# Start of an attention and experts kernel: identity and w1 loaded in pieces, the norm of tile 0 on VectorE, the first product waiting by 128 channels

## What was changed

The load of the identity is issued ahead of that of w1, and w1 is loaded as two pieces of 128 channels with a semaphore each. The norm of tile 0 is computed by VectorE, as (x - mean) times the inverse root, with the mean from its own moments and the inverse root as soon as GpSimd has it; tile 1 stays on ScalarE with scale and shift. On ScalarE the rounding of the first chunk of w1 stands ahead of the two of x, and that of the second behind them; on VectorE the first chunk's lower part is computed behind the norm and ahead of those of x, the second's behind them, ahead of the moments of tile 1. The first product of q and k waits for the operands of each chunk ahead of that chunk's matmuls, not for both chunks at once, and two dummy matmuls, not three, stand ahead of it (each written as one matmul of 512 columns).

```diff
--- before.py
+++ after.py
@@ -271,11 +271,12 @@
         eng.wait_ge(sem, n)
 
 
-def three_products(pe, out, lhs_hi, lhs_lo, rhs_hi, rhs_lo, chunks):
+def three_products(pe, out, lhs_hi, lhs_lo, rhs_hi, rhs_lo, chunks, ready=lambda c: None):
 
     pairs = [(lhs_hi, rhs_hi), (lhs_hi, rhs_lo), (lhs_lo, rhs_hi)]
     last = None
     for c in range(chunks):
+        ready(c)
         for n, (a, b) in enumerate(pairs):
             last = pe.matmul(out, a(c), b(c), start=(c == 0 and n == 0), stop=(c == chunks - 1 and n == 2))
     return last
@@ -454,8 +455,9 @@
 
         s_x = [sem(f"x_loaded{t}") for t in ("0a", "0b", "1")]
         s_bv = sem("b1_of_v_loaded")
-        s_id, s_w1, s_b1, s_mask, s_eb = (sem(n) for n in (
-            "ident_loaded", "w1_loaded", "b1_loaded", "masks_loaded", "expert_bias_loaded"))
+        s_w1 = [sem(f"w1_loaded{c}") for c in range(KC)]
+        s_id, s_b1, s_mask, s_eb = (sem(n) for n in (
+            "ident_loaded", "b1_loaded", "masks_loaded", "expert_bias_loaded"))
         norms = [Norm(sb, sem, n, exponent, pieces=2 if n == "norm_y" else 1)
                  for n in ("norm_x", "norm_z", "norm_x1", "norm_y")]
         n_x, n_z, n_x1, n_y = norms
@@ -545,8 +547,9 @@
                 for q in range(2):
                     sp.dma_start(x[:, 0, 2 * q:2 * q + 2], x_in[2 * q * P:2 * (q + 1) * P, :].rearrange(
                         "(s p) d -> p s d", p=P)).then_inc(s_x[q], 16)
-                sp.dma_start(w1s, w1_in).then_inc(s_w1, 16)
                 sp.dma_start(ident[:], ident_in).then_inc(s_id, 16)
+                for c in range(KC):
+                    sp.dma_start(w1s[:, c], w1_in[:, c]).then_inc(s_w1[c], 16)
                 sp.dma_start(x[:, 1], x_in[TILE:2 * TILE, :].rearrange("(s p) d -> p s d", p=P)).then_inc(s_x[2], 16)
                 sp.dma_start(place_stage, place_in.rearrange("p a m -> p (a m)")).then_inc(s_place, 16)
                 sp.dma_start(bv, b1v_in).then_inc(s_bv, 16)
@@ -732,11 +735,17 @@
                 def x_moments(t):
                     n_x.moments(dve, t, lambda s: x[:, t, s], lambda s: dve.wait_ge(s_x[2 if t else s // 2], 16))
 
-                x_moments(0)
-                for c in range(KC):
+                def split_w1(c):
                     dve.wait_ge(s_w1h, c + 1)
                     dve.tensor_tensor(w1[1][:, c], w1s[:, c], w1[0][:, c].bitcast(F32), ALU.subtract
                                       ).then_inc(s_w1l, 1)
+
+                x_moments(0)
+                dve.wait_ge(n_x.power, 1)
+                for s in range(SUB):
+                    dve.tensor_scalar(xn[:, s], x[:, 0, s], n_x.mv[:, 0, s, 0:1], n_x.rs[:, 0, s:s + 1],
+                                      ALU.subtract, ALU.mult).then_inc(n_x.done, 1)
+                split_w1(0)
 
                 def split_x(t):
                     for c in range(KC):
@@ -775,6 +784,7 @@
                             last.then_inc(s_pd, 1)
 
                 split_x(0)
+                split_w1(1)
                 x_moments(1)
                 dve.wait_ge(s_mask, 32)
                 dve.wait_ge(s_id, 16)
@@ -977,6 +987,10 @@
                     after(act, s_xT, KC * t)
                     n_x.apply(act, t, lambda s: x[:, t, s], lambda s: xn[:, s])
 
+                def round_w1(c):
+                    act.wait_ge(s_w1[c], 16)
+                    act.activation(w1[0][:, c], w1s[:, c], ACT.Copy).then_inc(s_w1h, 1)
+
                 def round_x(t):
                     for c in range(KC):
                         act.wait_ge(s_xT, KC * t + c + 1)
@@ -1004,11 +1018,9 @@
                                 last = act.activation(dst, src, ACT.Copy)
                             last.then_inc(s_pa, 1)
 
-                normed(0)
-                act.wait_ge(s_w1, 16)
-                for c in range(KC):
-                    act.activation(w1[0][:, c], w1s[:, c], ACT.Copy).then_inc(s_w1h, 1)
+                round_w1(0)
                 round_x(0)
+                round_w1(1)
                 act.wait_ge(s_place, 16)
                 act.activation(place_flat, place_stage, ACT.Copy).then_inc(s_placer, 1)
                 normed(1)
@@ -1107,11 +1119,11 @@
                             last = pe.transpose(out[:, c, s * P:(s + 1) * P], xn[:, s, c * P:(c + 1) * P], ident[:])
                     last.then_inc(signal, KC)
 
-                def qk_product(n, o):
+                def qk_product(n, o, ready=lambda c: None):
                     t, c = QK_ORDER[n]
                     cols = slice(c * P, (c + 1) * P)
                     three_products(pe, o, lambda k: w1[0][:, k, cols], lambda k: w1[1][:, k, cols],
-                                   lambda k: xh[:, t, k], lambda k: xl[:, t, k], KC).then_inc(s_q, 1)
+                                   lambda k: xh[:, t, k], lambda k: xl[:, t, k], KC, ready).then_inc(s_q, 1)
 
                 def v_product(n, o):
                     for b in range(2):
@@ -1137,10 +1149,13 @@
                         last.then_inc(s_pl, 1)
 
                 transposes(0, n_x, ps_x, s_xT)
-                turn(TILE, 3)
-                pe.wait_ge(s_w1l, KC)
-                pe.wait_ge(s_xl, KC)
-                qk_product(0, ps[:, 2])
+                turn(TILE, 2)
+
+                def first_chunks(c):
+                    pe.wait_ge(s_w1l, c + 1)
+                    pe.wait_ge(s_xl, c + 1)
+
+                qk_product(0, ps[:, 2], first_chunks)
                 qk_product(1, ps[:, 3])
                 v_product(0, ps[:, 6])
                 transposes(1, n_x, ps_x, s_xT)
```

## What the kernel has to compute

```python
def _layernorm(x, axis=-1, eps=1e-05):
    m = jnp.mean(x, axis=axis, keepdims=True)
    v = jnp.var(x, axis=axis, keepdims=True)
    return (x - m) / jnp.sqrt(v + eps)
...
    y = jnp.einsum('bse,ef->bsf', x, W1) + b1        # E = 256, 16 heads of 16
    y = y.reshape(B, S, H, -1).transpose(0, 2, 1, 3)
    q, k, v = jnp.split(y, 3, axis=-1)
    w = jnp.einsum('bhqd,bhkd->bhqk', q, k) / dk
    w = w * mask - NEG_BIG * (1.0 - mask)
    w = jax.nn.softmax(w, axis=-1)
    attn = jnp.einsum('bhqk,bhkd->bhqd', w, v)
    attn = attn.transpose(0, 2, 1, 3).reshape(B, S, E)
    return jnp.einsum('bse,ef->bsf', attn, W2) + b2
...
    # experts: top 8 of 16 by sigmoid gates, all 16 and a shared one computed, silu(x Wg) * (x Wu) Wd, combined
...
    x = x + _layernorm(_L0_attn_ref(_layernorm(x, axis=-1), L0_attn_W1, ...), axis=-1)
    x = x + _layernorm(_L0_ffn_ref(_layernorm(x, axis=-1), L0_ffn_gate_w, ...), axis=-1)
    return x
```

## The kernel as it stood

| | before |
|---|---|
| median of 3 runs | 527.24 us (526.42 to 543.86) |
| the profiled execution | 527.73 us |
| its span on the slowest core (core 2) | 525.9 us |
| spans of the 8 cores | 519.5 to 525.9 us |
| TensorE busy with matmuls | 491.0 us (93%) |
| VectorE busy | 355.5 us (68%) |
| ScalarE busy | 200.8 us (38%) |
| GpSimd busy | 190.2 us (36%) |
| chain that ended last, share of TensorE | 78% |
| the same, of VectorE and of DMA | 10% and 4% |

### Profiler output for the unedited kernel

One profiled execution on the slowest core, in us unless ns is written; L12 is line 12 of the kernel. 1 busy time (PEld: TensorE's weight loads), 2 busy tenths in 40 slices (PEclk: granted clock), 3 DMA queues, 4 the chain that ended last, 5 costly groups with the idle time before them and its releaser, 6 DMA issues.

```text
span 525.9 us, 7726 instructions; the slowest of 8 cores (519.5 to 525.9 us)
## 1 busy us (share of the span) xinstructions
PE 491.0 (93%) x2892; PEld 384.9 (73%) x2892; DVE 355.5 (68%) x731; ACT 200.8 (38%) x366; POOL 190.2 (36%) x219
## 2 busy tenths in 40 slices
PE   7799787998999799999999999999999999999993
PEld 3677563665657454688788888888888888888883
DVE  3569883579974975176768666675766666675776
ACT  4441245655462669433223323232232323232233
POOL 7794012333321432203008855324552355310013
PEclk9999799999999999999999999999999999999998
DMA  7369645002000022200001130111101210000002
GB/s 212 88 139 233 150 91 156 4 5 62 3 2 3 2 63 62 62 1 1 2 1 58 63 121 3 58 62 60 34 29 60 61 60 1 1 1 1 0 1 80
DMA packets 14956, 27.57 MB, mean 52 GB/s; under 512 B 5852, under 2 KB 8552, under 8 KB 14920
## 3 DMA queue, kind: packets, MB, share of 16 engines
q1 hardware_dynamic: 13560, 26.87, 18.7%
q0 software_dynamic: 1152, 0.20, 0.5%
q10 hardware_dynamic: 208, 0.02, 0.0%
HBM read 21.53 MB, written 5.24 MB: 51 GB/s over the span
## 4 chain that ended last, share of the span: by engine, by line
PE 78%; DVE 10%; DMA 4%; ACT 3%; issue 2%; POOL 1%; ACTq 1%; SPq 0%; POOLq 0%; DVEq 0%
PE banks L280 58%; PE banks L1159 10%; PE banks L1261 5%; DVE max L923 3%; PE banks L1163 2%; DMA sums<-attn_raw 2%; ACT probs L1055 1%; PE banks L1134 1%; DMA q_stack<-neg_max 1%; ACT normed L336 1%; DMA x<-in_x 1%; DMA inverse_by_head<-inverse_parts 1%; ACTq L537 0%; DVE xT_lo L744 0%; DVE k_stack L819 0%
## 5 line engine op out<-in xcount | busy, mean ns | idle before, releaser
L280 PE MATMUL banks<-xT_hi,k_stack 128*128 128x512 f32 x544 | 176.7, 396 | 1.0 <-issue 0.8
L280 PEld LDWEIGHTS banks<-xT_hi,k_stack 128*128 128x128 f32 x544 | 102.3, 188 | 24.8 <-issue 1.6
L923 DVE TENSOR_REDUCE max<-banks 128x1 f32<-128x512 f32 (+3 forms) x160 | 93.5, 627 | 28.5 <-PE banks L1163 17.8
L1055 ACT ACTIVATE probs<-banks 128x512 f32<-128x512 f32 (+2 forms) x160 | 82.0, 559 | 78.2 <-PE banks L1163 61.6
L280 PE MATMUL banks<-xT_lo,k_stack 128*128 128x512 f32 x272 | 107.5, 395 | 0.0
L280 PEld LDWEIGHTS banks<-k_stack 128*128 128x128 f32 x816 | 101.9, 190 | 4.3 <-DVE k_stack L844 0.9
L280 PE MATMUL banks<-k_stack 128*128 128x256 f32 x816 | 103.2, 282 | 0.7 <-DVE k_stack L844 0.7
L1079 ACT ACTIVATE probs<-banks 128x512 f32<-128x512 f32 x68 | 40.7, 598 | 162.6 <-PE banks L280 162.5
L838 DVE SCALAR_TENSOR_TENSOR probs<-probs,banks 128x512 f32<-128x512 f32 x68 | 46.7, 687 | 78.5 <-ACT probs L1079 78.4
L695 POOL TENSOR_TENSOR k_stack<-w_stage,one 128x512 fp32r<-128x512 f32 x39 | 45.1, 1155 | 114.2 <-PE banks L280 114.2
L1159 PE MATMUL banks<-q_stack,k_stack 128*128 128x512 f32 (+2 forms) x192 | 64.3, 388 | 5.5 <-DMA q_stack<-neg_max 3.5
(11 more groups left out here) (121 smaller groups left out, 442.1 us busy)
## 6 DMA issues: line engine op xcount, KB each, us to landing
w_stage<-in_w SPq DMA_DIRECT2D x18, 768.0 KB, 5.0
qk_scratch<-qk_hi SPq DMA_DIRECT2D x8, 256.0 KB, 6.1
qk_scratch<-qk_lo SPq DMA_DIRECT2D x8, 256.0 KB, 6.8
q_stack<-qk_scratch SPq DMA_DIRECT2D x12, 128.0 KB, 3.2
k_stack<-qk_scratch SPq DMA_DIRECT2D x6, 256.0 KB, 5.8
out<-x SPq DMA_DIRECT2D x4, 256.0 KB, 2.1
w_stage<-in_place SPq DMA_DIRECT2D x1, 768.0 KB, 10.9
q_stack<-qk_scratch SPq DMA_DIRECT2D x12, 64.0 KB, 3.6
```

The lines of the kernel that those rows point to most:

```text
L280: last = pe.matmul(out, a(c), b(c), start=(c == 0 and n == 0), stop=(c == chunks - 1 and n == 2))
L923: dve.tensor_reduce(m[:, par[0]:par[-1] + 1, pr, i % SUB], heads(step, par, 0, seen(n, i, part)), AX.X, ALU.max).then_inc(s_mx, 1)
L1055: act.activation(pt[:, key % PROBS, 2 * pr + par[0]:2 * pr + par[-1] + 1, 0:w], heads(step, par, wide - w, wide), ACT.Exp, scale=float(DH) ...
```

## A guess before measuring

The prediction took one chain of dependent steps to bound the first 15 of 526 us, no engine being full; tile 1's moments 1.4 us earlier, counted as 1.3 us, gave 525.7 us, between 523.9 and 527.6.

## Timing with the edit

Change in run time: +0.52%.

The kernel became a little slower: 530.62 us as the median of 8 runs, against 527.94 us for 8 runs of the kernel before beside them. The ratio is 1.0052, with a 95% interval of 1.0036 to 1.0068, so about 2.7 us were lost where 1.3 us had been forecast as won.

The account below looks back on a forecast made before the run.

Parts of the forecast that it names:

- The price of the norm: Tile 0's norm on VectorE: priced from the moments at 0.33 us per 128x256 pass, estimated from 8.0 to 9.35 us.
- The transposes: After tile 0's norm: with the identity loaded ahead of w1, they follow the norm and end near 9.75 us.
- What the prediction set behind the transposes: Rounding x 1.1, w1's second half 0.8, its subtraction 0.95 us: from 9.8 to about 12.65 us, then tile 1's moments.
- The sum: Whole kernel: tile 1's moments begin 1.4 us earlier, 1.3 us counted as gain, 525.7 us predicted.
- a shift at tile 1 arrives nearly whole: From tile 1's moments through the scores to the end: later work follows by semaphores, so a gain arrives nearly whole, once.
- TensorE's clock: First products: one warming matmul less and a wait lower the clock to 0.71, some 1.9 us more, for about 528 us.

## Review

### Why the prediction was wrong

**The main cause.** The norm of tile 0 on VectorE ran into the fills of the q and k stacks that GpSimd makes at the same time. Written as `tensor_scalar` with one tensor input, three of its four instructions waited for a 1.83 to 1.85 us memset each and took 1.97 us; the norm took 6.09 us, and the start of tile 1's moments moved from 13.8 to 17.6 us (medians of the cores). With the fills held back until the norm was done, each instruction took 0.41 us, the norm 1.39 us, and the kernel 527.25 us, the time of the kernel before (ratio 1.0005, 0.9987 to 1.0023). With the norm alone moved to VectorE, and nothing else of the change, the kernel took 530.53 us (ratio 1.0063, 1.0043 to 1.0083); with the norm alone put back on ScalarE, and all else of the change kept, it took 526.84 us (1.0004, 0.9985 to 1.0023).

The Trainium skill, in "SBUF — State Buffer", section "Who interferes with whom", says that VectorE in a two-port mode and GpSimd share a pair of ports as a lock, that `tensor_scalar` is among the operations that can take it, and that the loser "**fully blocks**". This trace agrees as to the blocking: 1.97 us beside the fills, 0.41 us without them; which mode the norm ran in, no run here shows. The same section of the Trainium skill says that an instruction with two inputs in SBUF contends only with GpSimd work that reads SBUF; the fills only write, and the norm written as `scalar_tensor_tensor`, with the inverse root broadcast as a second input, took 0.47 us an instruction across a fill, which agrees too (528.05 us, ratio 1.0009, 0.9990 to 1.0029).

**The price of the norm, the step that failed.** The prediction took 0.33 us for a pass over 128x256 from another instruction, the one that computes the moments, and set the norm from 8.0 to 9.35 us; it ended at 14.66 us. The price was right for an undisturbed instruction: (1.39 - 0.41) / 3 is 0.33 us from start to start with the fills held. What was left out is what ran beside it. The timeline of the kernel before already had a fill on GpSimd from 8.28 us on, and two more behind it; the moments that gave the price, at 14.03 us, ran while no fill did:

```profile
...
2.86 1.80 POOL L654 MEMSET k_stack<- 32x2048 f32 x1
...
4.01 0.75 DVE L301 BATCH_NORM_STATS2 norm_x_stats<-x 128x6 f32<-128x256 f32 x2 [4.01 <-DMA x<-in_x]
...
5.33 0.75 DVE L301 BATCH_NORM_STATS2 norm_x_stats<-x 128x6 f32<-128x256 f32 x2 [0.56 <-DMA x<-in_x]
...
8.28 1.80 POOL L654 MEMSET k_stack<- 64x2048 f32 x1
...
10.14 1.80 POOL L654 MEMSET q_stack<- 32x2048 f32 x1
...
11.99 1.80 POOL L654 MEMSET k_stack<- 32x2048 f32 x1
...
14.03 1.40 DVE L301 BATCH_NORM_STATS2 norm_x_stats<-x 128x6 f32<-128x256 f32 x4
...
```

A price taken from the moments beside a fill would not have warned either. Two of tile 0's moments, the same instruction, ran from 4.01 us on beside a fill for all but their last 0.1 us, and took 0.75 us; the next two, from 5.33 us on without a fill, took 0.75 us as well. Both this instruction and the norm have one tensor input, but only the norm waited for fills.

**The transposes, a second step that failed.** The prediction let the transposes follow the norm and end near 9.75 us, since the identity would no longer hold them, and counted 1.4 us at the moments of tile 1. With the fills held back, the norm ended at 8.68 us on the slowest core, but the transposes started at 10.31 us, behind the ten dummy matmuls that TensorE works off first (2.86 us on, for 7.61 us). On each of the eight cores they started as the dummy matmuls ended, at 8.7 to 10.3 us, for these took 5.96 to 7.61 us by core; the kernel before had them at 9.7 to 10.3 us. What the prediction set behind the transposes came out: 2.9 us from their end to the moments of tile 1, and 2.8 us measured there (11.35 to 14.11 us). So the norm without the collision brought the moments of tile 1 only from 13.8 to 13.2 us, and the time showed no difference. The dummy matmuls were on TensorE before too, but on six of the eight cores they had ended 0.3 us or more ahead of the transposes, by 9.1 to 9.4 us.

**The sum.** From the 527.24 us of the kernel before, the 1.3 us that the prediction counted give 525.9 us and not the 525.7 us that it states; this changes nothing in the account.

**That a shift at tile 1 arrives nearly whole.** The runs do not settle it. By one profile each, in the median of the cores, the changed kernel was 3.8 us late at the moments of tile 1, 3.3 us at the first scores (37.3 against 34.0), 2.4 us at the first values (63.7 against 61.3) and 1.4 us at the last values (217.1 against 215.7). On most cores a wait that had been there before became shorter. What TensorE waited for from 44 to 75 us, in the slowest core of the kernel before, and then of the changed kernel (total us, times, longest):

```profile
...
PE banks L1159 <- DMA q_stack<-neg_max: 3.5, 1, 3.5
...
```

```profile
...
PE banks L1174 <- DMA q_stack<-neg_max: 0.3, 1, 0.3
...
```

The wait for the rows of maxima to be placed was 0.3 to 3.5 us before, on the seven cores that had it, and 0.3 to 1.2 us after. That this wait took up a part of the delay is read from the two traces, and no run isolated it. Nor is the 1.4 us what the runs lost: the profiled execution of the kernel before was a long one, with 525.0 us for its median core, where the median core took 523 us in the median of 29 runs. In the runs the changed kernel lost 2.7 us, and the kernel with the norm alone on VectorE, 2.7 us late at the moments of tile 1, lost 3.4 us (530.53 against 527.09 us). How much of a delay there reaches the end stays open.

**TensorE's clock, named as the strongest way to a slower time.** It did fall, on six of the eight cores of the changed kernel (0.50 to 0.65 from 14.0 to 18.2 us, and 1.00 on the other two), but behind the norm and not by the dummy matmul left out. Busy time by stretch on the slowest core of the changed kernel (stretch, its length, then busy us and instructions of PE, PEld, DVE, ACT and POOL, PEclk, DMA share, GB/s):

```profile
...
11.00:15.00 4.00, 1.09 (x6) 0.62 (x7) 4.00 (x3) 0.00 (x0) 3.45 (x2) 0.93 0.53 187
15.00:18.20 3.20, 3.20 (x7) 1.43 (x6) 2.65 (x5) 2.76 (x4) 0.00 (x0) 0.56 0.00 0
18.20:22.40 4.20, 4.20 (x25) 3.64 (x23) 2.98 (x14) 1.04 (x3) 1.86 (x3) 1.00 0.08 17
...
50.00:60.00 10.00, 8.56 (x43) 5.49 (x41) 9.97 (x21) 0.46 (x1) 1.31 (x2) 1.00 0.71 204
```

While TensorE waited for the norm it was busy 1.09 of 4 us, and the granted clock in the next 3.2 us was 0.56, so most of that stretch at the lower of its two levels (1.2 GHz). From 18.2 us, where nearly all of the first products run, it was 1.00 again. These products lay beside the chain: the moments of tile 1 did not wait for them. From 50 to 60 us, the stretch whose clock of 0.71 had been the warning, it was 1.00. With the fills held back, the kernel left out the same dummy matmul, the clock was 1.00 from 12 to 19 us, and nothing was lost. In the kernel with the norm alone on VectorE, which kept that dummy matmul, the clock fell too, to 0.50 from 14.0 to 18.9 us on its slowest core, and there the chain did run through TensorE.

### What to carry to other kernels

Before a step moves to VectorE, read on the timeline what GpSimd does in the very microseconds it will run in, and not only whether VectorE is free: the same pass took 0.41 us alone and 1.97 us behind a memset. A price taken from another instruction of the same size does not tell this: the moments took the same time beside a memset and without one. Where the two must overlap, a form with two tensor inputs passed it too (0.47 us), and holding the GpSimd work back by 1.25 us cost nothing here. And look for what else holds the next engine: the earlier norm gained nothing that could be measured, since TensorE was still busy with its own dummy matmuls.

### What the hardware showed that was not expected

The delay went nearly all one way: three fills of 1.83 to 1.85 us each cost VectorE 4.7 us (6.09 us beside them, 1.39 us with them held back), while the fills themselves took at most 0.05 us longer than the 1.80 us that they took beside the norm with two tensor inputs. An instruction that waits in this way is shown as busy in the profile, not as idle: VectorE's busy time rose by 5.5 us for a norm of 1.39 us, and no view of waits names GpSimd for it, beyond the 1.2 us for the inverse root ahead of the norm. The same happened to a small cast: with the two-input norm, the copy of 12x128 values for the spread matrix started at 17.52 us, a memset began at 17.58 us, and the copy took 1.94 us; in the kernel before it took 0.24 us with no memset beside it. It was not on the chain there. In the changed kernel it happened on two of the eight cores, and on one of them the three small casts of masks, identity and spread matrix, 1.87 to 1.95 us each beside two memsets, took 3.4 us of its chain (21.68 to 25.09 us). That core was not the slowest.
